# 16-bit transposes of the second attention: by the DMA crossbar in place of TensorE and ScalarE

### Which function is being tuned?

```python
xn = layernorm(x)
q = (xn @ Wq.T).reshape(B, T, 16, 8).transpose(0, 2, 1, 3)
v = (xn @ Wv.T).reshape(B, T, 16, 8).transpose(0, 2, 1, 3)
q = q * cos + rotate_half(q) * sin
k_pos = cos + rotate_half(ones(T, 8)) * sin          # the keys are a table, not data
sim = einsum('bhid,jd->bhij', q, k_pos) * 8 ** -0.5
out = einsum('bhij,bhjd->bhid', softmax(sim), v)
x = x + out.reshape(B, T, 128) @ Wo.T + bo + mixture_of_experts(xn)
```

### Which lines change?

The 16-bit transposes of the queries (both sequences) and of the packed maxima of groups 2 to 7 are issued as transposing DMAs from SyncE, SBUF to SBUF. Groups 0 and 1 stay as they were. One DMA turns one tile of queries of all 16 heads, so a sequence takes four; one DMA per pair of heads turns the whole packed group (128 x 512, 128 KB), into a buffer of its own for each pair. Waits on semaphores follow: the packing of a group's second pair waits for the first pair's DMA, and the copy of the second sequence's strips for DMAs too.

```diff
-        c.qT = sb("qT", [P, NG, SEQ], F16)
+        c.qT = [sb(f"qT{b}", [P, NG, SEQ], F16) for b in range(BATCH)]
...
+            at1.move_queries(sp, 0)
+            at1.move_maxima(sp)
             experts.store(sp)
...
-    DOWN, QUERIES, TURN_QUERIES = (9, 0), (12, 1), ((14, 1), (15, 1))
+    DOWN, QUERIES = (9, 0), (12, 1)
...
-             (1, 2): ("norm",), (1, 3): ("queries",), (2, 0): ("router",), (2, 1): ("sums 0",), (2, 3): ("turn 0",),
-             (3, 1): ("sums 1",), (3, 3): ("turn 1",)},
+             (1, 2): ("norm",), (1, 3): ("queries",), (2, 0): ("router",), (2, 1): ("sums 0",),
+             (3, 1): ("sums 1",)},
...
+    MOVED_FROM, QUERIES_BEFORE = 2, 3
...
-        return [(group, s // 2)] if s % 2 == 0 and 0 < group < GROUPS else []
+        return [(group, s // 2)] if s % 2 == 0 and 0 < group < self.MOVED_FROM else []
...
-            if b == 0:
-                pe.wait_ge(self.c.beside.queries_turned, g // 2 + 1)
+            pe.wait_ge(self.queries_turned, 16 * NB * (b + 1))
...
+            if group >= self.MOVED_FROM:
+                pe.wait_ge(self.maxima_turned, 16 * (self.moved_pair(group, s // 2) + 1))
...
+        if group >= self.MOVED_FROM and heads.start > 0:
+
+            eng.wait_ge(self.maxima_turned, 16 * (self.moved_pair(group, 0) + 1))
...
+    def moved_pair(self, group, pair):
+
+        return 2 * (group - self.MOVED_FROM) + pair
+
+    def move_queries(self, sp, b):
+
+        sp.wait_ge(self.rotated_ready, b + 1)
+        for t in range(NB):
+            sp.dma_start_transpose(self.qT[b][:, :, t * P:(t + 1) * P],
+                                   self.packed[:, t, :, :].rearrange("p h s -> p (h s)")
+                                   ).then_inc(self.queries_turned, 16)
+
+    def move_maxima(self, sp):
+        for group in range(self.MOVED_FROM, GROUPS):
+            if group == self.QUERIES_BEFORE:
+                self.move_queries(sp, 1)
+            for pair in range(2):
+
+                sp.wait_ge(self.scored, 2 * GH * (group - 2) + (GH * (pair + 1) if group > self.MOVED_FROM else 2 * GH))
+                sp.wait_ge(self.max_packed, self.pair_packed(group, pair))
+                sp.dma_start_transpose(self.qmT[group % 2][pair][:, :].rearrange("p (t q) -> p t q", t=NB),
+                                       self.packed_max[:, group % NG, :, :, :].rearrange("p t h s -> p (t h s)")
+                                       ).then_inc(self.maxima_turned, 16)
...
-                pool.wait_ge(self.spare_filled, self.nth("pair", (NG * (b - 1) + g + n - 1, 1)))
+                pool.wait_ge(self.spare_filled, self.nth("pair", (1, 1)))
+                pool.wait_ge(self.maxima_turned, 16 * (self.moved_pair(NG * (b - 1) + g + n - 1, 1) + 1))
```

More of the change, by code:

```diff
@@ L134, in build @@
         c.product = [sb(f"product{k}", [P, SEQ]) for k in range(NHID)]
-        c.hidden = [[[sb(f"hidden{j}_{k}_{n}", [P, SEQ], F16) for n in ("hi", "lo")] for k in range(n_hid)]
-                    for j, n_hid in enumerate((NHID, NFH))]
+        c.hidden = [[[sb(f"hidden0_{k}_{n}", [P, SEQ], F16) for n in ("hi", "lo")] for k in range(NHID)]]
         c.q, c.rotated, c.crossed = (sb(n, [P, NB, H, DH]) for n in ("q", "rotated", "crossed"))
         c.packed_max = sb("packed_max", [P, NG, NB, GH, STRIP], F16)
-        c.qT = sb("qT", [P, NG, SEQ], F16)
+        c.qT = [sb(f"qT{b}", [P, NG, SEQ], F16) for b in range(BATCH)]
         c.norm0 = Norm(nc, c, ctx, "norm0", (5, 7))
@@ L160, in build @@
         c.attention1 = Attention1(nc, c, ctx)
+        c.hidden.append([[sb(f"hidden1_{k}_{n}", [P, SEQ], F16) for n in ("hi", "lo")] for k in range(NFH)])
         program(nc, c)
@@ L1278, in __init__ @@
             sem, ("up_ready", "product_ready", "hi_done", "lo_done", "out_ready", "added"))
-        self.queries_ready, self.queries_taken, self.packed_turned, self.queries_turned = map(
-            sem, ("queries_ready", "queries_taken", "packed_turned", "queries_turned"))
+        self.queries_ready, self.queries_taken = map(sem, ("queries_ready", "queries_taken"))
     def wait_left(self, pe, at):
@@ L1294, in wait_left @@
             pe.wait_ge(self.queries_taken, 1)
-        elif at in self.TURN_QUERIES:
-            pe.wait_ge(self.queries_turned, self.TURN_QUERIES.index(at) + 1)
     def tensor(self, pe, u, window):
         c, at = self.c, (u, window)
-        if at in (*self.GATE, *self.UP, self.DOWN, *self.TURNS, self.QUERIES, *self.TURN_QUERIES):
+        if at in (*self.GATE, *self.UP, self.DOWN, *self.TURNS, self.QUERIES):
             pe.wait_ge(c.attention0.pT_copied, 6 * u + 3 * window)
@@ L1330, in tensor @@
             mm.then_inc(self.queries_ready, 1)
[L1331 to L1340, removed]
     def scalar(self, act, u, window):
@@ L1356, in scalar @@
                            ).then_inc(self.queries_taken, 1)
[L1357 to L1361, removed]
     def vector(self, dve, u, place):
@@ L1516 @@
     AFTER = ("sums 2", "sums 3", "mixed", "out")
-    TURNED = {"turn 0": (0, 1), "turn 1": (2, 3)}
     AHEAD = 7
@@ L1541, in __init__ @@
         self.packed, self.zero, self.val = c.packed, c.zero, c.val
-        self.qmT = [sb(f"qmT{n}", [P, SEQ], F16) for n in range(2)]
+        self.qmT = [[sb(f"qmT{n}_{pair}", [P, SEQ], F16) for pair in range(2)] for n in range(2)]
         self.neg_max = [sb(f"neg_max{n}", [P, NB, GH]) for n in range(2)]
@@ L1559, in __init__ @@
             sem, ("cleared", "rotating", "rotated_ready"))
+        self.queries_turned, self.maxima_turned = map(sem, ("queries_turned", "maxima_turned"))
         self.strips_copied, self.values_ready, self.inverted, self.bias_added = map(
@@ L1613, in project @@
                                start=k == 0, stop=k == 2)
-        mm.then_inc(self.spare_filled, 1)
[L1616 to L1623, removed]
         mm.then_inc(self.spare_filled, 1)
@@ L1655, in max_scores @@
         if k == 0:
-            if b == 0:
-                pe.wait_ge(self.c.beside.queries_turned, g // 2 + 1)
-            else:
-                pe.wait_ge(self.spare_emptied, self.nth(b - 1, f"turn {g // 2}"))
+            pe.wait_ge(self.queries_turned, 16 * NB * (b + 1))
         wait(pe, self.max_done, n - 1)
-        pe.matmul(self.max_bank[n % 2], self.qT[:, g, t * P:(t + 1) * P], self.c.keys[:, s, 0, :],
+        pe.matmul(self.max_bank[n % 2], self.qT[b][:, g, t * P:(t + 1) * P], self.c.keys[:, s, 0, :],
                   start=True, stop=True).then_inc(self.max_scored, 1)
@@ L1668, in scores @@
         if half == 0 and (s % 2 == 0 or group == 0):
-            use = (0, f"head {s}") if group == 0 else ("pair", (group, s // 2))
-            pe.wait_ge(self.spare_emptied, self.nth(*use))
+            if group >= self.MOVED_FROM:
+                pe.wait_ge(self.maxima_turned, 16 * (self.moved_pair(group, s // 2) + 1))
+            else:
+                use = (0, f"head {s}") if group == 0 else ("pair", (group, s // 2))
+                pe.wait_ge(self.spare_emptied, self.nth(*use))
         wait(pe, self.exp_done, 2 * GH * group + 2 * s + half - 1)
+        queries = self.qmT[group % 2][s // 2 if group >= self.MOVED_FROM else 0]
         for n in range(2):
@@ L1676, in scores @@
             mm = pe.matmul(self.s_bank[half][:, n * SEQ:(n + 1) * SEQ], self.c.keys[:, s, 1, key * P:(key + 1) * P],
-                           self.qmT[group % 2][:, :], start=True, stop=True)
+                           queries[:, :], start=True, stop=True)
         mm.then_inc(self.scored, 1)
@@ L1750, in tensor @@
                         self.project_out(pe, b)
-                    elif use.startswith("turn"):
-                        self.turn_queries(pe, b, use, b + 1)
                     else:
@@ L1822, in take_queries @@
         self.take(act, at, "queries", self.q[:, :, :, :].rearrange("p t h d -> p (t h d)"), self.spare)
[L1824 to L1827, removed]
     def take_head(self, act, s):
@@ L1833, in take_head @@
         wait(act, self.scored, 2 * s)
-        self.take(act, 0, f"head {s}", self.qmT[0][rows, :], self.spare[rows, :].bitcast(F16)[:, 0:SEQ])
+        self.take(act, 0, f"head {s}", self.qmT[0][0][rows, :], self.spare[rows, :].bitcast(F16)[:, 0:SEQ])
     def take_pair(self, act, group, pair):
@@ L1839, in take_pair @@
         wait(act, self.scored, 2 * GH * group + GH if pair else 2 * GH * (group - 1))
-        self.take(act, "pair", (group, pair), self.qmT[group % 2][rows, :], self.spare[rows, :].bitcast(F16)[:, 0:SEQ])
+        self.take(act, "pair", (group, pair), self.qmT[group % 2][0][rows, :], self.spare[rows, :].bitcast(F16)[:, 0:SEQ])
     def take_values(self, act, lo, hi):
@@ L1876, in scalar @@
                         self.take(act, b, use, self.mixedT[:, :], self.spare)
-                    elif use.startswith("turn"):
-                        self.take_turned(act, b, use)
                 self.exponentials(act, group, s, 0)
@@ L2058, in gpsimd @@
             pool.wait_ge(self.spare_emptied, self.nth(b - 1, "queries"))
```

(1 more changed line is left out.)

### What did one profiled run look like?

The page is one execution under the profiler, slowest core; times in us unless marked ns, Lnnn a source line. Parts: engine busy times, 40 slices in busy tenths (PEclk is TensorE's granted clock), DMA queues, the critical chain, the costliest instruction groups (busy, mean ns, idle before and its releaser), DMA issues.

```text
span 384.2 us, 8433 instructions; the slowest of 8 cores (382.4 to 384.2 us)
## 1 busy us (share of the span) xinstructions
PE 360.0 (94%) x2908; PEld 206.4 (54%) x2908; DVE 263.3 (69%) x736; ACT 280.7 (73%) x638; POOL 207.1 (54%) x316
## 2 busy tenths in 40 slices
PE   7978999999999999998977999999999899999995
PEld 7445666656667666665544343333334236666663
DVE  3786666766665865666598978878887415666666
ACT  1578999999897999998645766876785766555562
POOL 5588878888898686786460546020000004656551
PEclk9999999999999999999999999999999999999999
DMA  4745554556343443330000000000000000001000
GB/s 81 256 97 139 140 131 114 121 113 132 95 105 91 103 92 84 82 83 4 0 2 2 0 2 0 3 0 2 1 0 3 0 2 2 1 2 30 0 2 27
DMA packets 15257, 20.56 MB, mean 54 GB/s; under 512 B 2800, under 2 KB 9200, under 8 KB 15216
## 3 DMA queue, kind: packets, MB, share of 16 engines
q1 hardware_dynamic: 15072, 19.78, 21.7%
q10 hardware_dynamic: 144, 0.26, 0.5%
HBM read 7.71 MB, written 0.52 MB: 21 GB/s over the span
## 4 chain that ended last, share of the span: by engine, by line
PE 65%; DVE 19%; ACT 6%; issue 4%; DMA 3%; POOL 2%; SPq 1%; DVEq 0%; ACTq 0%
PE psum L1137 11%; PE psum L873 7%; PE psum L1689 6%; DVE at_neg_max L1899 6%; PE psum L842 6%; PE psum L1148 5%; PE psum L1663 5%; PE psum L861 5%; PE psum L808 5%; PE psum L1676 4%; DVE psum L1036 4%; PE psum L822 3%; ACT at_prob L952 2%; DVE at_halves L1024 2%; ACT at_probT L1850 2%
## 5 line engine op out<-in xcount | busy, mean ns | idle before, releaser
L1899 DVE TENSOR_REDUCE at_neg_max<-psum 128x1 f32<-128x512 f32 x128 | 83.5, 685 | 16.9 <-PE psum L1663 16.6
L1036 DVE CUSTOM_DVE_ANT_0 psum<-psum,causal 128x512 f32<-128x512 f32 (+3 forms) x128 | 59.0, 523 | 33.5 <-PE psum L842 33.5
L1850 ACT ACTIVATE at_probT<-psum 128x1024 f32<-128x1024 f32 x64 | 62.7, 1022 | 25.4 <-PE psum L1676 25.1
L1050 POOL TENSOR_SCALAR at_prob<-at_prob,at_inv_total 128x128 f32<-128x128 f32 (+1 forms) x124 | 63.6, 531 | 30.3 <-DVE at_inv_total L1043 30.3
L952 ACT ACTIVATE at_prob<-psum,at_neg_max 128x512 f32<-128x512 f32 (+3 forms) x128 | 66.9, 547 | 10.9 <-DVE at_neg_max L1036 10.9
L1204 POOL TENSOR_TENSOR hidden_lo<-product,hidden_hi 128x512 f16<-128x512 f32 x33 | 37.6, 1157 | 39.1 <-ACT hidden_hi L1193 38.8
L1663 PE MATMUL psum<-keys,qT 128*128 128x512 f16 x128 | 45.0, 383 | 4.5 <-DVE at_neg_max L1899 3.3
L963 ACT ACTIVATE at_probT<-psum 128x512 f32<-128x512 f32 (+3 forms) x128 | 45.7, 456 | 0.5
L861 PE MATMUL psum<-ident,at_prob 128*128 128x128 f32 x320 | 41.4, 276 | 2.3 <-POOL at_prob L1050 1.9
L842 PE MATMUL psum<-at_key,at_query 128*128 128x128 f16 (+7 forms) x256 | 40.9, 299 | 1.1 <-DMA at_key<-at_halves 0.8
L1676 PE MATMUL psum<-at_qmT,keys 128*128 128x512 f16 x128 | 37.8, 380 | 2.6 <-ACT at_qmT L1817 2.5
(11 more groups left out here) (247 smaller groups left out, 794.2 us busy)
## 6 DMA issues: line engine op xcount, KB each, us to landing
at_key<-at_halves SPq DMA_DIRECT2D x60, 128.0 KB, 2.4
at_query<-at_halves SPq DMA_DIRECT2D x60, 64.0 KB, 2.0
loaded_moe<-in_moe SPq DMA_DIRECT2D x4, 512.0 KB, 4.5
loaded_moe_down<-in_moe_down SPq DMA_DIRECT2D x2, 512.0 KB, 5.0
keys<-in_keys SPq DMA_DIRECT2D x4, 256.0 KB, 3.7
loaded_qk<-in_qk SPq DMA_DIRECT2D x3, 256.0 KB, 9.1
loaded_v<-in_v SPq DMA_DIRECT2D x1, 512.0 KB, 4.7
loaded_w<-in_w SPq DMA_DIRECT2D x1, 512.0 KB, 7.9
```

Source lines behind the costliest of these rows:

```text
L1036: op = dve.tensor_tensor_reduce(out=self.place[i], in0=self.place[i], in1=mask, scale=-1.0, scalar=-MASKED, op0=ALU.add, op1=ALU.min, accu ...
L1050: op = eng.tensor_scalar(prob, prob, self.inv_total[j][:, i:i + 1], 1.0, ALU.mult, ALU.mult)
L1850: act.activation(self.probT[group % 2][:, s, 2 * half:2 * half + 2, :].rearrange("p k t -> p (k t)"), self.s_bank[half], ACT.Exp, scale=RO ...
L1899: dve.tensor_reduce(self.neg_max[group % 2][:, t, s:s + 1], self.max_bank[n % 2], AX_X, ALU.max, negate=True).then_inc(self.max_done, 1)
```

### How fast was the old version?

| | before |
|---|---|
| time, median of 3 runs | 386.01 us (385.7 to 386.85) |
| profiled execution, span of the slowest core | 384.2 us |
| spans of the eight cores | 382.4 to 384.2 us |
| granted TensorE clock | 0.996 to 1.000 |
| PE busy | 360.0 us (94%) |
| ACT busy | 280.7 us (73%) |
| DVE busy | 263.3 us (69%) |
| POOL busy | 207.1 us (54%) |

### Did it help?

Change in run time: -1.4%.

The kernel takes 380.75 us (median of 4 runs, 380.35 to 382.23) beside 386.43 us before: ratio 0.986, 95% interval 0.984 to 0.988, so 5.7 us less. The profiled execution took 380.62 us; its slowest core, core 2, spans 378.7 us, the eight cores 374.9 to 378.7.

What follows compares the result with a forecast made beforehand. TensorE was taken to bound the second attention; about 8 us removed (4.2 TensorE, 1.8 copy, 0.9 queries and as much beside the first attention), less some 3 given back by VectorE, left 5: 381.5 us predicted, range 375 to 397 us.

Steps and rivals of the forecast that it cites:

- all twelve sets: Second attention, 12 moved pairs: four transposes each cost the chain 0.35 us on TensorE, 4.2 us in all.
- What the change removes: Both attentions: TensorE's transposes of maxima and queries, and ScalarE's copies, taken out; together about 8 us.
- the queries: Query transposes, 0.45 us per eight: 0.9 us in the second attention, as much beside the first.
- the hand-over to ScalarE: Second attention: ScalarE's copy of qmT leaves the chain, the exponential before it stays; 6 x 0.3 = 1.8 us.
- ScalarE's copy costs where TensorE waits for it: Second attention: the copy costs 0.47 us of chain where it counts, at about half of the pairs.
- VectorE, whose maxima follow one another closely, gives back some 3 us of it: Second attention: closely spaced VectorE maxima give back some 3 of about 8 us, leaving 5 if no DMA is awaited.
- The transposing DMA lands in 3.5 to 4 us: Packed maxima, second attention: landing in 3.5 to 4 us with semaphores; nearest known, a plain 128 KB move, 2.4 us.
- The slack: Second attention, packed maxima ready to first score needing them: 4.06 us, which just holds the landing; shorter period has less.
- The rival: Second attention: 5.5 us crossbar stalls TensorE 1.5 us at 12 pairs, 18 us less 8: 396 us; slower given 0.34.

### Why the forecast came true, and which step of it was wrong

The change made the kernel 5.7 us faster, 386.4 to 380.75 us; the forecast was 381.5 us. The main cause is TensorE's own time. In the second attention TensorE has next to no gap (before, it was busy 19.4 us of the 20 from 240 to 260 us), and the transposing DMAs take four transposes off it for each of 12 pairs of heads. With these transposes put back, their output unused and ScalarE's copies still out, the stretch that holds eleven of the twelve sets (from the second attention's first value matmul to its last maxima score) took 83.2 or 83.3 us on every core, where the two halves of the change, measured one by one, add up to 79.3: 4 us, against 4.2 for all twelve sets in the forecast. That kernel took 382.7 us, 1 to 2 us more than the whole change and not 4, for it had no late DMA (below).

- **What the change removes: about 8 us.** Right in sum. With the queries alone moved the stretches touched lost 2.0 us, with the maxima alone 6.0. By terms: the queries gave 1.45 us beside the first attention and 0.5 in the second, forecast 0.9 and 0.9; the hand-over to ScalarE gave 2.0, forecast 1.8.
- **ScalarE's copy costs where TensorE waits for it.** Right, and sharper than put: it was the hand-over alone. With twelve copies of 0.62 us put back on ScalarE, feeding nothing, the undisturbed cores' stretch stayed at 79.8 us.
- **VectorE, whose maxima follow one another closely, gives back some 3 us of it.** This step failed. TensorE's waits for VectorE's maxima rose from 3.3 us to 3.8 on the whole span, 0.5 us on every core, and the two halves' gains add to the full 8 with that already in them. What ate the difference is a wait that was not foreseen at that place: the DMA of group 4's first pair landed in 4.0 to 5.2 us in place of 2.3, TensorE stood 0.8 to 2.0 us, and on two cores its clock was at half for 3.4 us afterwards. That stretch of the second attention took 80.2 to 82.9 us over the cores where the halves give 79.3, a loss of 0.9 to 3.6 us. So the forecast time was met by luck in this respect: a wrong term of nearly the right size stood in for a loss that was not in the sum.
- **The transposing DMA lands in 3.5 to 4 us.** Too long: 2.3 us, where the plain move of as many bytes took 2.4. The slack had been read as 4.06 us, from the packed maxima ready to the start of the first score that needs them. It held the four transposes (0.35 us) and TensorE's own wait for the copy (0.24 us), which both go: for the first pair of heads of group 4 it was 3.35 us after the change, and a landing of 3.5 to 4 us would not have fitted into it.
- **The rival, a transposing DMA so slow (5.5 us) that TensorE waits 1.5 us at each pair.** Such a wait came at one pair of twelve, and not because transposing is slow. Of that DMA's 16 parts 15 had landed after 2.3 us on core 2; the last, two of its 544 packets, ran only as a fetch of 16,384 bytes ended, on every core. With 64 short warm-up matmuls at the start of TensorE's program replaced by 16 of four times the width, so 48 fewer, and nothing else changed, the fetch came 10 us later, that pair landed in 2.3 us on all cores, and smaller latenesses appeared where the fetches now fell; the kernel took 379.8 us.

What stays open: the time that a kernel without any such collision would take (the one of 379.8 us still has some), why two cores' clock fell after a pause of 1.9 to 2.0 us and two others' did not, what held the last two packets on the cores where the fetch's record starts only after they were due, and why the queries' transposes gave more than their TensorE time beside the first attention. There, 1.45 us went where the transposes' time was put at 0.9. The two 1 us ScalarE copies had gone too; before the change the chain ran through one of them, and TensorE waited 0.4 us for it. The two were not tried apart.

The Trainium skill, "DMA: Bandwidth & Descriptors", section "Why a DMA increments its semaphore by 16 and not by 1", says that the up to 16 engines on which a DMA runs finish independently and only the full count means that all has landed. The 15 and 1 of this trace agree.

### What carries over to other kernels?

Where TensorE has no gap, as here, its 16-bit transposes are worth moving even at 0.35 us for four, provided that the data is ready 3 us or more ahead (these DMAs landed in 2.3 us); count TensorE's time and the hand-over wait, not the copying engine's busy time. After such a change look at each core and at the longest landing, not the median: a landing can hang on its last sixteenth, which came only after an instruction fetch had ended, and it did so at the same place of the program on all eight cores. A change to the number of TensorE instructions moved that place here, and twelve more ScalarE instructions most likely moved another fetch, so that differences of a microsecond or two between variants may be this and nothing else.

### What did the runs show of the hardware?

- A transposing DMA of 128 x 512 16-bit elements, SBUF to SBUF, held SyncE's queue for 1.19 us and landed in 2.3 us; four in a row landed in 2.5 each at the median, 1.27 us of the queue each (the fourth of the first sequence took 3.5 to 4.1 us, with other moves under way; nothing waited for it).
- Instruction fetches of 16,384 bytes took 0.9 to 2.3 us beside such a DMA, and its last part landed 0.9 to 1.15 us after the fetch had ended. One of 8,192 bytes, in the kernel with twelve unused ScalarE copies, did the same to another.
- TensorE's clock halved on two of four cores after a pause of 1.9 to 2.0 us: it fell 0.8 to 1.2 us after the work had resumed and stayed low for 3.4 us.
